# The last sequence's rotation moves from GpSimd to VectorE

### Which function is being tuned?

```python
    # end of the attention layer
    h = _ln(x) * g2 + beta2
    ff = _gelu2(h @ W1 + b1) @ W2 + b2
    return x + ff

    # rotation, ct, st, cp, sp from the sequence's theta and phi
    x0, x1, x2, x3 = (e[..., 0], e[..., 1], e[..., 2], e[..., 3])
    out = jnp.stack([x0 * ct + x1 * st, -x0 * st + x1 * ct,
                     x2 * cp + x3 * sp, -x2 * sp + x3 * cp], axis=-1)
```

### Which lines change?

The rotation becomes a function of the engine and of the semaphores. GpSimd calls it for all sequences but the last; VectorE calls it for the last (pair 8, lane 1) behind that sequence's residual sum, with three semaphores of its own. SyncE's loop ends a pair earlier; the last two stores follow it, the last one waiting for VectorE's semaphore. The whole diff:

```diff
@@ -1620,7 +1620,7 @@
         rs = per_lane("c_rs", [P, TC])
 
         s = {n: sem(f"c_{n}") for n in ("own", "ve", "rstd", "norm", "normT", "h", "h_hi", "h_lo", "out_mm", "x4b",
-                                        "x5", "rot1", "rot2", "rotated")}
+                                        "x5", "rot1", "rot2", "rotated", "last1", "last2", "last")}
 
         ff_mm, ff_act, ff_hi, ff_lo = sem("c_ff_mm"), sem("c_ff_act"), sem("c_ff_hi"), sem("c_ff_lo")
         stored = [sem(f"c_stored{l}") for l in range(LANES)]
@@ -1630,6 +1630,24 @@
 
         def x4(i, l):
             return t["x3"][:, bass.ds(LANES * i + l, 1), :, :].rearrange("p o c d -> p (o c) d")
+
+        def last_on_pool(i):
+
+            return not isinstance(i, int)
+
+        def rotate(eng, i, l, n, done):
+
+            fours = [tile[:, :, :].rearrange("p c (g j) -> p (c g) j", j=4) for tile in (x5[l], rot1[l], rot2[l])]
+            eng.tensor_tensor(fours[1], fours[0], t["rot"][:, 0, bass.ds(LANES * i + l, 1), :]
+                              .to_broadcast([P, TC * D // 4, 4]), ALU.mult).then_inc(s[done[0]], 1)
+            for j in range(4):
+                last = eng.tensor_tensor(fours[2][:, :, j:j + 1], fours[0][:, :, (j ^ 1):(j ^ 1) + 1],
+                                         t["rot"][:, 1, bass.ds(LANES * i + l, 1), j:j + 1]
+                                         .to_broadcast([P, TC * D // 4, 1]), ALU.mult)
+            last.then_inc(s[done[1]], 1)
+            eng.wait_ge(s[done[0]], n)
+            eng.wait_ge(s[done[1]], n)
+            eng.tensor_tensor(rot1[l][:, :, :], rot1[l][:, :, :], rot2[l][:, :, :], ALU.add).then_inc(s[done[2]], 1)
 
         def turns(eng, prepare, work):
 
@@ -1643,10 +1661,17 @@
 
         @block.sync
         def _(sp):
-            with sp.Fori(0, PAIRS) as i:
+            def store(i, l):
+                sp.dma_start(out[LANES * i + l].rearrange("(c p) d -> p c d", p=P), rot1[l][:, :, :]).then_inc(stored[l], 16)
+
+            with sp.Fori(0, PAIRS - 1) as i:
                 for l in range(LANES):
                     wait_apart(sp, s["rotated"], LANES * i + (l + 1))
-                    sp.dma_start(out[LANES * i + l].rearrange("(c p) d -> p c d", p=P), rot1[l][:, :, :]).then_inc(stored[l], 16)
+                    store(i, l)
+            sp.wait_ge(s["rotated"], B - 1)
+            store(PAIRS - 1, 0)
+            sp.wait_ge(s["last"], 1)
+            store(PAIRS - 1, 1)
             for l in range(LANES):
                 sp.wait_ge(stored[l], 16 * PAIRS + 16)
 
@@ -1758,6 +1783,10 @@
                                       ALU.add).then_inc(s["x5"], 1)
                     if more:
                         low(i + 1, l)
+                    elif l == LANES - 1:
+                        dve.wait_ge(stored[l], 16 * i + 16)
+                        dve.wait_ge(s["x5"], n)
+                        rotate(dve, i, l, 1, ("last1", "last2", "last"))
 
             for step in (statistics, normalised, low):
                 for l in range(LANES):
@@ -1779,22 +1808,12 @@
             def work(i, next_):
                 for l in range(LANES):
                     next_(l)
-                for l in range(LANES):
+                for l in range(LANES if last_on_pool(i) else LANES - 1):
                     n = LANES * i + (l + 1)
-                    fours = [tile[:, :, :].rearrange("p c (g j) -> p (c g) j", j=4) for tile in (x5[l], rot1[l], rot2[l])]
                     pool.wait_ge(s["x5"], n)
 
                     pool.wait_ge(stored[l], 16 * i + 16)
-                    pool.tensor_tensor(fours[1], fours[0], t["rot"][:, 0, bass.ds(LANES * i + l, 1), :]
-                                       .to_broadcast([P, TC * D // 4, 4]), ALU.mult).then_inc(s["rot1"], 1)
-                    for j in range(4):
-                        last = pool.tensor_tensor(fours[2][:, :, j:j + 1], fours[0][:, :, (j ^ 1):(j ^ 1) + 1],
-                                                  t["rot"][:, 1, bass.ds(LANES * i + l, 1), j:j + 1]
-                                                  .to_broadcast([P, TC * D // 4, 1]), ALU.mult)
-                    last.then_inc(s["rot2"], 1)
-                    pool.wait_ge(s["rot1"], n)
-                    pool.wait_ge(s["rot2"], n)
-                    pool.tensor_tensor(rot1[l][:, :, :], rot1[l][:, :, :], rot2[l][:, :, :], ALU.add).then_inc(s["rotated"], 1)
+                    rotate(pool, i, l, n, ("rot1", "rot2", "rotated"))
             for l in range(LANES):
                 pool.sem_inc(stored[l], 16)
             turns(pool, prepare, work)

```

### Where does the old version spend its time?

The page is one execution under the profiler, slowest core; times in us unless marked ns, Lnnn a source line. Parts: engine busy times, 40 slices in busy tenths (PEclk is TensorE's granted clock), DMA queues, the critical chain, the costliest instruction groups (busy, mean ns, idle before and its releaser), DMA issues. The chain is left out here.

```text
span 860.7 us, 21642 instructions
## 1 busy us (share of the span) xinstructions
PE 779.9 (91%) x7349; PEld 676.6 (79%) x7349; DVE 656.5 (76%) x2218; ACT 589.4 (68%) x1282; POOL 619.8 (72%) x520
## 2 busy tenths in 40 slices
PE   5779889788888999999999999999985999999996
PEld 5558667677766888878787887888764999999996
DVE  3567998999888999989898997999885455555541
ACT  1156666565637888888888887889883567676661
POOL 0153556667677999999999999999952465556553
PEclk9889999999988999999999999999997999999999
DMA  8520611110214665655555555565500000000000
GB/s 280 173 76 14 204 51 38 38 51 26 64 33 123 205 183 183 198 175 189 173 191 179 182 176 182 162 208 184 177 2 1 13 12 24 24 24 24 24 25 24
DMA packets 90781, 92.85 MB, mean 108 GB/s; under 512 B 7534, under 2 KB 86296, under 8 KB 90552
## 3 DMA queue, kind: packets, MB, share of 16 engines
q1 hardware_dynamic: 88952, 88.41, 32.5%
q10 hardware_dynamic: 1728, 3.15, 1.3%
HBM read 87.32 MB, written 4.23 MB: 106 GB/s over the span
## 5 line engine op out<-in xcount | busy, mean ns | idle before, releaser
L1552 POOL TENSOR_TENSOR b_bias<-b_bias,b_mask_sum 128x1024 f32<-128x1024 f32 (+1 forms) x134 | 305.0, 2309 | 1.3
L1353 ACT ACTIVATE b_prob<-b_prob,b_lowest 128x256 f32<-128x256 f32 x512 | 228.4, 505 | 18.5 <-DVE b_lowest L1450 17.5
L1450 DVE CUSTOM_DVE_ANT_0 b_prob<-ps,b_bias 128x256 f32<-128x256 f32 x512 | 193.8, 420 | 23.0 <-PE ps L1247 14.8
L1262 PE MATMUL ps<-ident,b_prob 128*128 128x128 f32 x1024 | 142.3, 280 | 7.6 <-ACT b_prob L1353 4.4
L1262 PEld LDWEIGHTS ps<-ident,b_prob 128*128 128x128 f32 x1024 | 114.9, 142 | 22.8 <-issue 11.7
L1460 DVE COPY b_pT<-ps 128x512 f32<-128x512 f32 x128 | 87.5, 684 | 1.3 <-PE ps L1262 0.9
L1362 ACT ACTIVATE b_pT<-ps 128x512 f32<-128x512 f32 x128 | 75.6, 591 | 16.5 <-PE ps L1262 16.3
L530 PE MATMUL ps<-c_h_part,w_ff 128*128 128x256 f32 x256 | 73.7, 288 | 0.8 <-DVE c_h_part L1736 0.8
L532 PE MATMUL ps<-c_h_part,w_ff 128*128 128x256 f32 x256 | 73.0, 285 | 0.0
L531 PE MATMUL ps<-c_h_part,w_ff 128*128 128x256 f32 x256 | 72.8, 284 | 0.0
L530 PE MATMUL ps<-w_ff,c_act_part 128*128 128x256 f32 x256 | 72.6, 283 | 0.0
(11 more groups left out here) (197 smaller groups left out, 2101.8 us busy)
## 6 DMA issues: line engine op xcount, KB each, us to landing
b_bias<-in_fside_Bx16xSxS SPq DMA_DIRECT2D x64, 1024.0 KB, 5.4
x_lane<-in_x SPq DMA_DIRECT2D x16, 256.0 KB, 3.2
out<-c_rot SPq DMA_DIRECT2D x16, 256.0 KB, 2.1
a_ada<-ada_scratch ACTq DMA_DIRECT2D x12, 256.0 KB, 3.3
b_ff_raw<-in_ff SPq DMA_DIRECT2D x8, 256.0 KB, 5.2
rows<-in_rows SPq DMA_DIRECT2D x1, 1152.0 KB, 8.7
p_w<-in_L_cond_W SPq DMA_DIRECT2D x1, 1024.0 KB, 6.4
w_sr_w<-in_sr_w SPq DMA_DIRECT2D x2, 512.0 KB, 9.7
```

The source lines that it names most:

```text
L1262: last = pe.transpose(ps[:, T_BANK + x % 2, j * P:(j + 1) * P], prob[:, x % NP_, j * P:(j + 1) * P], t["ident"][:, :])
L1353: act.activation(prob[:, r, j * S:(j + 1) * S], prob[:, r, j * S:(j + 1) * S], ACT.Exp, bias=lowest[:, r, j:j + 1], scale=-1.0).then_inc(e ...
L1450: dve.tensor_tensor_reduce(prob[:, r, j * S:(j + 1) * S], ps[:, S_BANK + e, j * S:(j + 1) * S], bias[y % BURSTS][:, 2 * e + j, :], -1.0, 3 ...
L1552: done = pool.tensor_tensor(part, part, mask_sum[b % LANES][:, c:c + 1, :].to_broadcast([P, n, S]), ALU.add)
```

### How long did it take before?

| | before |
|---|---|
| time, median of 3 runs | 865.11 us (864.92 to 865.4) |
| profiled execution, its own time | 862.52 us |
| its span, first to last instruction | 860.7 us |
| granted TensorE clock, mean over the span | 0.966 |
| busy, PE / DVE / ACT / POOL | 91% / 76% / 68% / 72% |
| out<-c_rot, 256 KB store, issue to landing | 2.1 us |

### What did the forecast say?

The prediction took one serial chain behind TensorE's last product to bound the kernel's end. Moving the rotation to VectorE saves 4.16 - 2.4, about 1.75 us, the store 0.05 to 0.1: 865.1 - 1.8 = 863.3 us, range 862.5 to 864.3.

### Faster or slower?

The kernel needs nearly the same time, 0.26% less.

| | before | changed |
|---|---|---|
| time, median of 22 runs each, taken together | 864.64 us (861.61 to 866.71) | 861.58 us (858.63 to 865.19) |
| ratio | | 0.9974, 95% interval 0.9964 to 0.9985 |
| profiled execution, its own time / its span | 862.52 / 860.7 us | 858.63 / 856.8 us |
| first transpose of the feed-forward stage starts | 657.3 us | 655.1 us |
| TensorE's last product ends | 853.01 us | 850.76 us |

The account below looks back on a forecast made before the run.

Parts of the forecast that it names:

- the end is a serial chain: Behind TensorE's last product: VectorE's residual sum, then GpSimd alone for 4.16 us with nothing overlapping, then the store.
- the other rotations: In the loop, they stay on GpSimd, which has slack there, and cost nothing.
- The tail's gain, 1.8 us: Behind the last product: about 1.75 us from moving the rotation, 0.05 to 0.1 from the store's queue; together about 1.8.
- 2.4 us for the rotation on VectorE: Last rotation, six operations: 0.69 + 0.9 + 0.69 + 0.22 = 2.5 us, less about 0.1 for overlap.
- full-size operations: First multiply and sum of the last rotation on VectorE: 128x512 tensor_tensor operations, 0.69 us each.
- two waits of about 0.1 us: In VectorE's last rotation, two waits for its own result, about 0.11 us each.
- four strided multiplies: In the last rotation on VectorE, 128 elements each: 0.2 us each, 0.8 together, with strides 0.9.
- constant addresses of the last two stores: On the store's queue, a 37 ns register operation between last rotation and store leaves the path: 0.05 to 0.1 us.
- The predicted time of 863.3 us: Whole kernel: 865.1 - 1.8 = 863.3 us, range 862.5 to 864.3; faster by over 0.2% given 0.54.

### Why was the prediction right in its direction and wrong in its size?

The main cause of the gain is that the last sequence's rotation, which nothing overlaps, takes 2.73 us on VectorE where it took 4.16 us on GpSimd, and that its store starts about 0.2 us sooner: the tail, from TensorE's last product to the end of the span, is 6.04 us in place of 7.69. With the rotation put back on GpSimd and the rest of the change kept, the gain was gone: 864.89 us against 864.50 for the kernel before, ratio 1.0005 (0.9992 to 1.0019), with 4.15 us between the residual sum and the end of the rotation. With the rotation done nine times over, it came every 2.67 us on VectorE and every 4.17 us on GpSimd, and the time rose with it (882.0 and 898.3 us, where the kernel before had 863.3).

- **That the end is a serial chain: right.** The forecast said that GpSimd works alone for 4.16 us behind the residual sum and that the store follows. In the changed kernel VectorE stands in the same place in the chain, and the other rotations stayed on GpSimd and are not in it. The last one of these ends at 849.94 us, before TensorE's last product at 850.76:

```profile
848.65 1.29 POOL L1650 TENSOR_TENSOR c_rot<-c_rot,c_rot 128x512 f32<-128x512 f32 x1
```

- **The tail's gain, 1.8 us: nearly right, in part by luck, as two errors have opposite signs.** It measured 1.65 us. The forecast had 2.4 us for the rotation on VectorE, and it took 2.73. Its full-size operations were right at 0.69 us each, and its two waits of about 0.1 us as well. The term that was mis-sized is the four strided multiplies, put at 0.9 us: 0.8 from rows of another operation on 256 contiguous elements, 0.1 for the strides. They took 1.23. With contiguous operands in their place they took 0.89 us, so the stride of four elements cost 0.34 us and not 0.1. On the other side, constant addresses of the last two stores gave 0.2 us and not 0.05 to 0.1: a register operation and a move left the path between rotation and store. With only the stores put back into their loop, the tail was 6.27 us, and these 0.2 us were back.
- **What a VectorE operation costs.** Multiplies and sums of 512 contiguous float32 elements took 692 ns in the traces, and multiplies of 128 took 286 ns contiguous and 376 ns with every fourth element. The Trainium skill's page "VectorE: DVE Perf Modes", in its section on the TRN2 errata, gives (N+151)/0.96 ns for a float32 tensor_tensor of N elements; by it, an estimate is 691 ns for 512 and 291 ns for 128. The traces agree for contiguous operands, with 692 and 286 ns, and not for every fourth element, with 376. The Trainium skill's page "SBUF — State Buffer", in the section on the DMA port swizzle, says that SBUF has lines of 16 bytes, that each access which crosses to a new line pays, and that one can stride for free as far as four float32. At a stride of four float32 every element is in another 16 bytes, and the multiply grew from 286 to 376 ns: the direction agrees, but a stride of just four was not free here.
- **The predicted time of 863.3 us with a range of 862.5 to 864.3: the step that failed.** It was 865.1 - 1.8, with 865.1 taken as known because three runs of the kernel before lay within 0.5 us of each other, and the range left little room for the spread of executions. Over 22 runs the same kernel took 861.6 to 866.7 us, median 864.64, and the changed one 858.6 to 865.2, median 861.58. A range of 1.8 us was narrower than what a kernel does from one execution to the next. The measured median less the tail's gain, 864.64 - 1.65 = 863.0 us, would have been inside the range; the 1.4 us from there to 861.58 do not come from the tail, and their cause stays open. In a second comparison the changed kernel's median was 863.41 us. The ratio, 0.9974 (0.9964 to 0.9985), means 2.25 us, and its interval of 1.3 to 3.1 us holds the 1.65 us of the tail.
- **The lead of the changed kernel ahead of the tail is not an effect of the change.** Its first profiled execution was 2.2 us early when the feed-forward stage began, behind unchanged code; another execution of the same kernel was 1.8 us late there (659.1 us, against 657.3 before). In the second comparison, to which that execution belongs, the changed kernel took 863.41 us and the kernel before 864.50, ratio 0.9995 (0.9980 to 1.0009). The two comparisons of one kernel lie on both sides of 1.65 us, and both intervals hold it. Why their medians are as far apart as they are has not been settled; it is the reason not to credit the change with more than its tail shows.

### What carries over to other kernels?

Here the work behind the last product of the busiest engine was device time one for one, so such work is worth giving to whichever engine does it fastest, even where the loop leaves it to another. Read the gain of such a change from the stretch of the trace in which it acts, measured from an event that both kernels share (here the end of the last product), and not from the difference of two spans. A gain of 0.2% that is exact in the trace can be doubled or lost in a comparison of times, and the range of a forecast should be as wide as many executions spread, not as three that happen to agree. Price a short operation from a row with the same stride.

### What did the runs show of the hardware that was not expected?

One program loses or keeps some 1.7 us at about 238 us of its span from one execution to the next, together with a lower or the full granted clock of TensorE. Three stretches in which the conditioned blocks end: from and to in us, length, busy us and number of instructions of PE, PEld, DVE, ACT and POOL, then PEclk (the granted clock as a share of full speed, mean of the stretch), DMA share and GB/s; in the kernel before:

```profile
230.00:235.00 5.00, 2.90 (x16) 2.08 (x15) 3.38 (x11) 3.63 (x7) 4.05 (x5) 1.00 0.33 104
235.00:240.00 5.00, 5.00 (x17) 4.10 (x16) 2.97 (x11) 0.31 (x1) 2.29 (x4) 0.66 0.33 111
240.00:245.00 5.00, 5.00 (x25) 4.14 (x24) 3.08 (x9) 1.26 (x4) 2.19 (x3) 1.00 0.00 0
```

in the changed kernel's first execution:

```profile
230.00:235.00 5.00, 2.91 (x15) 2.12 (x14) 3.55 (x12) 3.46 (x7) 4.04 (x5) 1.00 0.36 99
235.00:240.00 5.00, 5.00 (x24) 4.13 (x24) 3.24 (x12) 1.57 (x4) 2.45 (x4) 1.00 0.34 115
240.00:245.00 5.00, 5.00 (x30) 4.58 (x29) 4.46 (x12) 1.78 (x3) 3.88 (x6) 1.00 0.00 0
```

and in its other execution:

```profile
230.00:235.00 5.00, 2.92 (x13) 2.06 (x12) 3.84 (x12) 3.02 (x6) 3.42 (x4) 0.90 0.50 154
235.00:240.00 5.00, 5.00 (x19) 4.16 (x19) 2.35 (x9) 0.94 (x3) 2.90 (x4) 0.76 0.18 61
240.00:245.00 5.00, 5.00 (x27) 4.23 (x26) 3.71 (x10) 1.19 (x4) 2.20 (x4) 1.00 0.00 0
```

Where the granted clock is 0.66 in the middle stretch, TensorE starts 17 matmuls there; at 1.00 it starts 24; at 0.90 and 0.76 over two stretches, 13 and 19. TensorE was busy for 2.90 to 2.92 of the 5 us ahead in all three. Where the clock was lower, ScalarE waited 5.67 and 5.65 us for the next product, and 3.94 us where it was not. The rows show that the lower clock and the longer wait come together; what decides whether the full clock is granted in an execution they don't show. Nor does this one stretch settle where the last stage begins: with nine rotations on GpSimd the wait was 5.66 us as well, and the stage began at 656.1 us, earlier than in the kernel before.
